# A shorter reciprocal root in the layer norm, and a two-part lookup of the chosen pairs, in an early-fusion block with product-key experts

### What is the reference?

```python
def _layernorm(x, axis=-1, eps=1e-05):
    m = jnp.mean(x, axis=axis, keepdims=True)
    v = jnp.var(x, axis=axis, keepdims=True)
    return (x - m) / jnp.sqrt(v + eps)
...
        s, idx = jax.lax.top_k(sub_scores, K)
        all_scores = (s[:, :, 0, :, None] + s[:, :, 1, None, :]).reshape(-1, H, K * K)
        all_idx = (idx[:, :, 0, :, None] * E + idx[:, :, 1, None, :]).reshape(-1, H, K * K)
        best_s, best_pos = jax.lax.top_k(all_scores, K)
        indices = jnp.take_along_axis(all_idx, best_pos, axis=-1)
        w_down = w_down_embed[indices]
        w_up = w_up_embed[indices]
        x = jnp.einsum('nd,nhkd->nhk', q_tok, w_down)
        x = jax.nn.gelu(x)
        vals = x * jax.nn.softmax(best_s, axis=-1)
        out = jnp.einsum('nhk,nhkd->nd', vals, w_up)
...
    h = jnp.concatenate([h, txt], axis=1)
    h = h + _L0_attn_ref(_layernorm(h, axis=-1), L0_attn_w_q, L0_attn_w_kv, L0_attn_w_out)
    h = h + _L0_ffn_ref(_layernorm(h, axis=-1), L0_ffn_Wq, L0_ffn_bq, L0_ffn_keys, L0_ffn_w_down_embed, L0_ffn_w_up_embed)
```

### What does the change do?

The norm's seed for the reciprocal root is computed straight from half of (variance + eps): the addition and the halving are one instruction, and the shift of the bits becomes a multiplication by -0.5 inside the instruction that subtracts from the magic number; the seed is negative, and each of the three Newton steps turns the sign. Of five instructions ahead of and beside the Newton steps, two are left (the shift, and the separate sum, go).

The lookup is split by rank. `PAIRS` holds the 20 pairs in order of their first rank. The pair of rank 0 is always column 0, so that its number is copied. Ranks 1 to 3 are compared with columns 1 to 14, and ranks 4 to 7 with columns 1 to 19. Per partition a pass over 8 x 8 x 20 = 1280 elements becomes two passes, over 8 x 3 x 14 = 336 and 8 x 4 x 19 = 608, 944 in all; there are three passes (compare, multiply, sum), and one copy more.

```diff
 NC = len(PAIRS)
+RANKS = [(k0, k1, 1 + max(n for n, (a, b) in enumerate(PAIRS) if (a + 1) * (b + 1) <= k1)) for k0, k1 in ((1, 4), (4, K))]
...
-RSQRT_SEED = 1597463007.0
 NEWTON = 3
+RSQRT_SEED = float(0x5f3759df - (1 << 22) - (1 << 31))
...
-        bits = sb("bits", [P, 1], I32)
...
-                link(nc.vector.tensor_scalar(yt[:], mv[:, 1:2], EPS, None, ALU.add))
-                link(nc.vector.tensor_scalar(bits[:], yt[:].bitcast(I32), 1, None, ALU.logical_shift_right))
-                nc.vector.tensor_scalar(y[:].bitcast(I32), bits[:], -1.0, RSQRT_SEED, ALU.mult, ALU.add)
-                link(nc.vector.tensor_scalar(hv[:], yt[:], -0.5, None, ALU.mult))
+                link(nc.vector.tensor_scalar(hv[:], mv[:, 1:2], EPS, 0.5, ALU.add, ALU.mult))
+                link(nc.vector.tensor_scalar(y[:].bitcast(I32), hv[:].bitcast(I32), -0.5, RSQRT_SEED, ALU.mult, ALU.add))
                 for _ in range(NEWTON):
                     link(nc.vector.scalar_tensor_tensor(yt[:], y[:], hv[:], y[:], ALU.mult, ALU.mult))
-                    link(nc.vector.scalar_tensor_tensor(y[:], yt[:], 1.5, y[:], ALU.add, ALU.mult))
+                    link(nc.vector.scalar_tensor_tensor(y[:], yt[:], 1.5, y[:], ALU.subtract, ALU.mult))
...
-                link(nc.vector.tensor_tensor(hit[:], best_f[:].unsqueeze(2).to_broadcast([P, NK, NC]),
-                                             number[:, 0:NC].unsqueeze(1).to_broadcast([P, NK, NC]), ALU.is_equal))
                 hits = hit[:].rearrange("p (h k) n -> p h k n", k=K)
-                link(nc.vector.tensor_tensor(hits, hits, cand[:, 1, :, :].unsqueeze(2).to_broadcast([P, PH, K, NC]),
-                                             ALU.mult))
-                link(nc.vector.tensor_reduce(best_f[:], hit[:], AX_X, ALU.add))
+                places = best_f[:].rearrange("p (h k) -> p h k", k=K)
+                spans = [(hits[:, :, k0:k1, 1:n1], places[:, :, k0:k1], slice(1, n1), [P, PH, k1 - k0, n1 - 1])
+                         for k0, k1, n1 in RANKS]
+                for part, place, n, shape in spans:
+                    last = nc.vector.tensor_tensor(
+                        part, place.unsqueeze(3).to_broadcast(shape),
+                        number[:, n].unsqueeze(1).unsqueeze(1).to_broadcast(shape), ALU.is_equal)
+                link(last)
+                for part, place, n, shape in spans:
+                    last = nc.vector.tensor_tensor(part, part, cand[:, 1, :, n].unsqueeze(2).to_broadcast(shape),
+                                                   ALU.mult)
+                link(last)
+                for part, place, n, shape in spans:
+                    nc.vector.tensor_reduce(place, part, AX_X, ALU.add)
+                link(nc.vector.tensor_copy(places[:, :, 0:1], cand[:, 1, :, 0:1]))
```

### Where does the old version spend its time?

One profiled execution on the slowest core, in us unless ns is written; L12 is line 12 of the kernel. 1 busy time (PEld: TensorE's weight loads), 2 busy tenths in 40 slices (PEclk: granted clock), 3 DMA queues, 4 the chain that ended last, 5 costly groups with the idle time before them and its releaser, 6 DMA issues.

```text
span 1174.8 us, 21297 instructions
## 1 busy us (share of the span) xinstructions
PE 988.9 (84%) x6557; PEld 737.8 (63%) x6557; DVE 918.4 (78%) x4795; ACT 553.9 (47%) x1427; POOL 800.4 (68%) x789
## 2 busy tenths in 40 slices
PE   8896786899966898987698988698987788987999
PEld 6443454777753677764577674467674567774777
DVE  2876989797789698789889689979688979598550
ACT  2013354564254566244657253656344556427570
POOL 1077777777777777777777775778775777775700
PEclk8798977998988799978899988899998799998999
DMA  2033343687753577744477754377764378773764
GB/s 86 3 97 101 99 152 105 199 270 216 235 152 101 158 254 250 240 140 139 128 241 261 233 155 126 102 239 262 229 193 123 101 228 266 232 239 102 250 201 157
DMA packets 98691, 207.48 MB, mean 177 GB/s; under 512 B 19473, under 2 KB 24338, under 8 KB 98578
## 3 DMA queue, kind: packets, MB, share of 16 engines
q0 software_dynamic: 36864, 100.71, 28.9%
q1 hardware_dynamic: 61138, 105.15, 26.9%
q10 hardware_dynamic: 576, 0.26, 0.1%
HBM read 204.87 MB, written 1.18 MB: 175 GB/s over the span
## 4 chain that ended last, share of the span: by engine, by line
PE 60%; DVE 24%; ACT 7%; issue 6%; POOL 3%; DMA 0%; DVEq 0%
PE X L962 16%; PE X L973 15%; PE ACC L928 10%; DVE stage L692 6%; PE A L949 5%; DVE stage L691 4%; PE A L1061 4%; DVE rows L607 3%; POOL rows L406 3%; DVE top_i L636 3%; ACT rows L446 2%; PE B L1037 2%; DVE top L633 2%; PE A L1062 1%; PE X L892 1%
## 5 line engine op out<-in xcount | busy, mean ns | idle before, releaser
L406 POOL DMA_INDIRECT rows<-in_table,idx x768 | 796.6, 1037 | 311.9 <-issue 232.1
L446 ACT ACTIVATE rows<-rows,vals 128x128 f32<-128x128 f32 x768 | 229.6, 393 | 10.6 <-DVE vals L615 10.6
L949 PE MATMUL A<-stage 64*128 64x128 f32 x1536 | 136.7, 336 | 107.0 <-issue 65.5
L962 PE MATMUL X<-q2Td,stage 128*128 128x128 f32 x1536 | 201.9, 293 | 19.6 <-ACT stage L465 19.3
L962 PEld LDWEIGHTS X<-q2Td,stage 128*128 128x128 f32 x1536 | 195.8, 206 | 30.3 <-issue 28.1
L928 PE MATMUL ACC<-rows,ident 128*128 128x512 f32 x384 | 199.8, 661 | 10.4 <-ACT rows L446 10.4
L949 PEld LDWEIGHTS A<-stage 64*128 64x128 f32 x1536 | 120.4, 236 | 125.1 <-issue 79.4
L973 PEld LDWEIGHTS X<-stage,gd 128*128 128x128 f32 x1536 | 174.8, 192 | 5.3 <-issue 5.3
L973 PE MATMUL X<-stage,gd 128*128 128x128 f32 x1536 | 176.8, 275 | 0.0
L465 ACT ACTIVATE stage<-X 128x512 f32<-128x512 f32 x192 | 114.0, 596 | 123.1 <-PE X L962 117.6
L607 DVE CUSTOM_DVE_ANT_0 rows<-rows,qin 128x128 f32<-128x128 f32 x768 | 166.8, 284 | 4.7 <-DMA rows<-in_table,idx 4.7
(11 more groups left out here) (153 smaller groups left out, 902.6 us busy)
## 6 DMA issues: line engine op xcount, KB each, us to landing
stage<-in_down_t SPq DMA_DIRECT2D x192, 256.0 KB, 4.0
stage<-in_up_t SPq DMA_DIRECT2D x192, 256.0 KB, 3.7
rows<-in_table,idx POOLq DMA_INDIRECT x768
h<-in_txt SPq DMA_DIRECT2D x16, 64.0 KB
gd<-in_patches SPq DMA_DIRECT2D x1, 768.0 KB
out<-res SPq DMA_DIRECT2D x10, 64.0 KB
gd<-in_wq_ffn SPq DMA_DIRECT2D x1, 512.0 KB, 6.1
gd<-in_keys SPq DMA_DIRECT2D x1, 512.0 KB, 6.7
```

The costliest lines, as they stand in the source:

```text
L406: nc.gpsimd.indirect_dma_start(rows[:, k, :], None, table, bass.IndirectOffsetOnAxis(ap=idx[:, j, k:k + 1], axis=0)).then_inc(s_rows[c], 16)
L446: ins = nc.scalar.activation(up, up, ACT.Copy, scale=vals[:, k:k + 1])
L949: last = mm(A[:, 2 * (s % 2) + h, n * P:(n + 1) * P], hot_i[r, buf, n, :], hot_w[r, buf, n, :], start=True, stop=True)
L962: last = mm(X[:, s % 2, n * P:(n + 1) * P], w[:, n, :], q2Td[:], start=True, stop=True)
```

### What were the times without the change?

| | |
|---|---|
| median of 3 runs | 1175.09 us (1174.98 to 1177.57) |
| the profiled execution, its own time | 1176.53 us |
| its span | 1174.8 us |
| busy: TensorE (PE) | 988.9 us, 84% |
| busy: VectorE (DVE) | 918.4 us, 78% |
| busy: GpSimd (POOL) | 800.4 us, 68% |
| busy: ScalarE (ACT) | 553.9 us, 47% |
| mean granted TensorE clock | 0.901 of full speed |
| chain that ended last | PE 60%, DVE 24%, ACT 7%, issue 6%, POOL 3% |

### Did it help?

Run time went down by 0.51%.

The changed kernel takes 1170.49 us (median of 7 runs, 1169.52 to 1172.54), the kernel before beside it 1176.51 us (median of 7 runs, the three of the table before among them). The ratio is 0.9949, with a 95% interval of 0.9937 to 0.9961: 6.0 us, or 0.5%, faster.

The account below looks back on a forecast made before the run. VectorE was taken to bound about one step of three, TensorE the others. Five first gathered steps give 5.7 us, patch steps with the opening norm 1.5: 7.2, less 1, for 1169 us (1164.5 to 1173.5).

Parts of the forecast that it names:

- The pieces: In the norm and lookup on VectorE: 0.25 us saved per norm, 36 times, and 0.64 per lookup, 18 times.
- one step that carried most of the sum: On the path, five first gathered steps save 1.14 us each, 5.7 in all.
- The opening: At the start, the two patch steps with the opening norm: perhaps 1.5 us together after their waits for other engines.
- The norm was to save 0.25 us: From the first removed instruction to the first Newton step: 0.63 us becomes 0.38, 0.25 saved, 36 times.
- A pass of the lookup: In each lookup pass of 1.52 us: 336 fewer elements save 0.35, the second instruction adds about 0.07.
- the whole lookup: In each lookup: three passes save 0.84 us, the linked copy takes back 0.20, leaving 0.64, 18 times.
- VectorE was to lose about 20 us of work: Over all norms and lookups VectorE loses 9.0 + 11.5, about 20 us of work.
- the two first groups were to give 2.3: In these groups, each first gathered step on the path was to save 1.14 us.
- One microsecond was taken off: From the summed saving of 7.2 us, 1 is taken off for what TensorE and the gathers hold back.

### Why the total was right and the account of it was not

The forecast was 1169 us, 6.1 less than the kernel before had then; the kernel took 1170.5, 6.0 less than the kernel before beside it. The pieces were sized well; one step that carried most of the sum was wrong, and the total was met by luck.

(The 18 tiles are two of patches and then groups of one dense and two gathered steps, five in all, with one dense step at the end. A group is called settled when its length no longer changes much from one to the next: the last two of five, in the changed kernel the last three. The opening is what comes ahead of the first group, up to the third lookup.)

**The main cause of the 6.0 us.** All of the gain comes from the first eight of 18 tiles, the opening and the first two groups: with the change in those tiles alone the kernel takes 1170.66 us (ratio 0.9948, 0.9933 to 0.9963), with the change in the last ten tiles alone 1176.4 us (0.9991, 0.9977 to 1.0005). In the settled groups the change is worth nothing that can be told: the last two take 361.87 us before and 361.79 after. There TensorE loses its lead at a place where its matmuls run at a granted clock of 0.50 in place of 0.86.

**The size of the pieces held.** The norm was to save 0.25 us: it takes 0.38 where it took 0.63. A pass of the lookup was to take about 1.24 us and does, down from 1.52; the whole lookup saved 0.75 where 0.64 was forecast, since a pass of the sum reaches the copy behind it in 1.12. VectorE was to lose about 20 us of work and lost 19.7.

**The step that failed: that the saving of five first gathered steps, "1.14 us each, 5.7 in all", stays on the path to the end.** In a settled group the first gathered step does gain about 1.07 us, and TensorE begins the second one 7.27 us ahead of the kernel before, where it had been 6.20 ahead. But the first 16 matmuls there then take 2.08 us in place of 1.30, at the lower of the two clock levels throughout (granted clock 0.50 in place of 0.86), and 40 matmuls later the lead is 6.30. The slow time did not grow by this: the granted clock over the group is 0.91 in both kernels, but in the changed one less of the slow time lies in the stretch before and more on these products. The group takes 180.90 us after and 180.92 before. With the change in the last ten tiles alone, which hold three of the five steps, nothing was gained that can be told (1176.4 us against 1176.18). So three of the five terms, 3.4 us of the 5.7, came to nothing. The chain of waits could not tell this: it shows who was waited for, and takes each instruction's duration as given.

**What tells the clock from mere slack.** With spare matmuls in TensorE's rests, whose results nobody reads, the granted clock of the run rises from 0.90 to 0.94, the products at the start of the second gathered step run at the same speed in the old and the new kernel (3.07 us for 24 of them), and the lead passes through; the last three groups are then 1.3 to 2.2 us shorter with the change than without, and the whole run 12.7 us (1159.8 against 1172.4). If the second step's work alone hid the gain, they would have stayed equal. But 1.3 to 2.2 us are more than the 1.07 that VectorE gives, so this pair of kernels shows that the lead can pass, not that the clock alone decides how much of it does.

**The early tiles gave more than forecast.** The opening, up to the third lookup, was to give 1.5 us; from the two kernels with old early tiles, that before and that with the change in the last ten tiles alone (130.66 and 129.82), to the two with new ones (128.73 and 128.01) it is 1.9. Up to the 12th lookup another 3.5 us come (543.4 on average against 539.9), where the two first groups were to give 2.3. Part of this is clock again, now as a gain: from the lookup of the first group's second gathered step to that of the next dense step 51.52 us pass in place of 52.41, at a granted clock of 0.97 in place of 0.93, and between the lookups of the second group's two gathered steps 66.65 in place of 68.21, at 0.90 in place of 0.87. The kernel before is two groups longer on the way to its settled rhythm (182.05 and 181.39 us, where the changed kernel has 180.72 and 180.84). That larger early gain stands in for the three groups that give nothing; the sum was met by two errors of opposite sign, which is chance.

**What was foreseen in direction only.** One microsecond was taken off for TensorE and the gathers. TensorE does hold the gain back, and by more: the 3.4 us of the last three of these steps.

**Each part alone** gives 3.3 us (the norm, ratio 0.9972, 0.9957 to 0.9988) and 5.8 us (the lookup, 0.9951, 0.9932 to 0.9969), with settled groups of 180.6 to 181.3 us in both. The norm's 3.3 is just what adding up on the path would give, but its settled groups (180.84, 180.93 and 181.31 us) are not shorter than those of the kernel before, so it did not come about that way.

**What stays open.** Why settled groups come out at about 180.9 us in the kernel before, in the changed one and in those with part of the change, and also in the kernel before with spare matmuls, at a clearly higher clock, is not settled; that a rhythm of the clock itself holds them is likely, and not shown. With the norm alone the 16 matmuls behind the rest take 1.16 us in one settled group and 2.08 in the next, so the place where a lead is lost is not always this one. The split of the early gain between VectorE's path and the clock was not isolated either.

The Trainium skill, page "TensorE: Matmul & The Clock Gate", section "What's actually happening", says that the window in which activity is watched is free-running and does not restart with the kernel. The trace agrees in so far as the same matmuls behind the same rest run slower (2.08 us against 1.30) when they come 1 us earlier; no run here moved that window itself.

### What carries over to other kernels?

When time is saved ahead of an engine whose clock depends on its recent work, compare the durations of that engine's same instructions before and after, and the granted clock of that short stretch, and not only the waits: the lead may be used up by slower instructions. The clock's mean over the run does not tell it; it is 0.901 before and after. Where a program repeats, compare the length of a settled repetition first; a gain that lies in the start alone does not grow with more repetitions. And try the change in a part of the repetitions: two such kernels told here in one comparison what a total, met by chance, had hidden.

### What did the hardware show that was not expected?

The same matmuls behind the same 2.5 us rest took 1.30 us or 2.08 us, at a granted clock of 0.86 or 0.50, though their arrival in the group differed by 1 us alone. Spare matmuls in five rests of each group, which do no useful work, raised the granted clock from 0.901 to 0.936 and made the kernel before 0.4% faster (0.9959, 0.9943 to 0.9974). Spare matmuls and change together are 1.4% faster than the kernel before (0.9856, 0.9839 to 0.9872), where the change alone gives 0.5%. On VectorE the second instruction of a pass, behind the first without a wait, cost little beside its elements: the pass takes 1.24 us for 944 elements in two instructions, against 1.52 for 1280 in one.
